# Projection and residual of a two-layer graph network in one pass of split-precision matmuls, with a changed start and end

### Which function is being tuned?

```python
x = layernorm(x + L0(x, adj))            # rows of 128 features
x = layernorm(x + L1(x, adj))
# L0: z = concat([x, (adj @ (x @ neigh_W.T)) / (adj.sum(1) + 1)]) @ lin_W.T
# L1: s*relu((adj @ x) @ W_agg) + (1-s)*x,  s = sigmoid(w)[:, None]
```

### What does the change do?

In row 0 the input x of a block is split into x1_hi and x1_lo, in the buffers that later hold the layer-1 features, and the two weights stand side by side as 256 columns, split too. Each chunk is then three fp32r matmuls of 256 columns (hi by hi, hi by lo, lo by hi), whose left half is h and whose right half is the residual. ScalarE copies the residual to SBUF, and the four fp32 matmuls at the turn of each row are gone. Beside that, both ends are rewritten: at the start the loads are issued in another order and from three queues, the first tile comes in two halves, TensorE does products on the identity ahead of and between the first steps, and the first tile's passes are ordered hi, lo, projection, adj_lo; at the end the two adj_hi passes of the last tile go in full width into the row's accumulator, only the adj_lo pass goes by halves, and the last two of four norms go to VectorE. The core of the diff:

```diff
-        placed.append((slot, loads[slot], free))
+        placed.append((slot, loads[slot] - (slot == 0), free))
...
+        with nc.sbuf_tensor("residual", [P, CHUNKS, FEAT], F32) as residual_sb:
+            pass
         x1_hi = sb("x1_hi", [P, CHUNKS, FEAT], F32R)
...
+        h_ps = ctx.enter_context(nc.psum_tensor("h_ps", [P, 2, TILE_CHUNKS, 2, FEAT], F32))
+        acc_partial = [h_ps[:, 1, 2 * n:2 * n + 2, :, :].rearrange("p c w f -> p (c w f)") for n in range(2)]
...
-            sp.dma_start(w_sb[:, :], w_nodes).then_inc(w_in, 16)
-            sp.dma_start(neigh_w[:, :], neigh_W).then_inc(weights_in, 16)
             sp.dma_start(lin_w[:, :, :], lin_WT).then_inc(weights_in, 16)
             sp.dma_start(x_cols[:, 0, :], xT[:, 0:BLOCK]).then_inc(x_in[0], 16)
+            for n in range(HALVES):
+                cols = slice(n * HALF_COLS, (n + 1) * HALF_COLS)
+                sp.dma_start(raw(0)[:, cols], adj_tiles[0, :, cols]).then_inc(first_in[n], 16)
             for p in range(len(JOBS)):
                 _, layer, b, tile, _ = job_of(p)
                 slot, _, free = PLACES[p]
-                if p + 1 < TILES:
-                    sp.dma_start(x_cols[:, p + 1, :], xT[:, (p + 1) * BLOCK:(p + 2) * BLOCK]).then_inc(x_in[p + 1], 16)
                 if free is not None and free[0] == "split":
                     sp.wait_ge(lo_made, free[1])
                 elif free is not None:
                     sp.wait_ge(tile_used, free[1])
-                sp.dma_start(raw(slot), adj_tiles[b * TILES + tile, :, :]).then_inc(tile_in[slot], 16)
+                if p:
+                    sp.dma_start(raw(slot), adj_tiles[b * TILES + tile, :, :]).then_inc(tile_in[slot], 16)
+                for t in (1, 2) if p == 0 else (p + 2,):
+                    if t < TILES:
+                        sp.dma_start(x_cols[:, t, :], xT[:, t * BLOCK:(t + 1) * BLOCK]).then_inc(x_in[t], 16)
...
+            def input_hi(t):
+                act.wait_ge(x_in[t], 16)
+                nc.scalar.copy(x1_hi_flat[:, t * BLOCK:(t + 1) * BLOCK], x_cols[:, t, :]).then_inc(x_hi_made, 1)
             def project_hi(t):
                 act.wait_ge(h_summed, t + 1)
-                src = h_ps[t % 2][:, :].rearrange("p (c f) -> p c f", c=TILE_CHUNKS)
-                nc.scalar.copy(h_hi[:, t * TILE_CHUNKS:(t + 1) * TILE_CHUNKS, 0:LAST],
-                               src[:, :, 0:LAST]).then_inc(h_hi_made, 1)
+                chunks = slice(t * TILE_CHUNKS, (t + 1) * TILE_CHUNKS)
+                nc.scalar.copy(h_hi[:, chunks, 0:LAST], h_ps[:, t % 2, :, 0, 0:LAST]).then_inc(h_hi_made, 1)
+            def residual(t):
+                act.wait_ge(h_lo_made, t + 1)
+                nc.scalar.copy(residual_sb[:, t * TILE_CHUNKS:(t + 1) * TILE_CHUNKS, :],
+                               h_ps[:, t % 2, :, 1, :]).then_inc(resid_made, 1)
...
+            def first_cast(n):
+                act.wait_ge(first_in[n], 16)
+                cols = slice(n * HALF_COLS, (n + 1) * HALF_COLS)
+                return nc.scalar.copy(adj_hi[:, 0, cols], raw(0)[:, cols])
+            input_hi(0)
+            first_cast(0).then_inc(first_hi_made, 1)
             project_hi(0)
-            for p in range(len(JOBS) + TAIL):
+            first_cast(1).then_inc(hi_made, 1)
+            residual(0)
+            input_hi(1)
+            input_hi(2)
+            for p in range(1, len(JOBS) + TAIL):
...
+                    if p < TILES:
+                        residual(p)
+                    if p + 2 < TILES:
+                        input_hi(p + 2)
...
-            for e in range(ENDS):
-                act.wait_ge(half_shift, e + 1)
-                for s in range(e * END_SUBS, (e + 1) * END_SUBS):
-                    done = nc.scalar.activation(stage[:, s, :], ybuf[:, s, :], ACT.Identity,
-                                                bias=shift[:, s:s + 1], scale=rstd[:, s:s + 1])
-                done.then_inc(half_normed, 1)
+            act.wait_ge(half_shift, 1)
+            for s in range(END_SUBS):
+                done = nc.scalar.activation(stage[:, s, :], ybuf[:, s, :], ACT.Identity, bias=shift[:, s:s + 1],
+                                            scale=rstd[:, s:s + 1])
+            done.then_inc(half_normed, 1)
...
+            dve.wait_ge(ident_made, 1)
+            dve.wait_ge(weights_in, 16)
+            nc.vector.tensor_tensor(first_w[:, 1, :], lin_w[:, 0, :], ident[:, :], ALU.add).then_inc(m_made, 1)
+            dve.wait_ge(g_copied, 1)
+            nc.vector.tensor_scalar(first_w[:, 0, :], g_raw[:, :], g_raw[:, LAST:FEAT], None, ALU.subtract).then_inc(g_shifted, 1)
+            dve.wait_ge(first_w_hi_made, 1)
+            nc.vector.tensor_tensor(first_w_lo, first_w_flat, first_w_hi.bitcast(F32),
+                                    ALU.subtract).then_inc(first_w_lo_made, 1)
...
+            def input_lo(t):
+                dve.wait_ge(x_hi_made, t + 1)
+                nc.vector.tensor_tensor(x1_lo_flat[:, t * BLOCK:(t + 1) * BLOCK], x_cols[:, t, :],
+                                        x1_hi_flat[:, t * BLOCK:(t + 1) * BLOCK].bitcast(F32), ALU.subtract).then_inc(x_lo_made, 1)
...
-                        nc.vector.tensor_tensor(y_flat[r % 2], resid[:, :], part_flat, ALU.add).then_inc(y_made, 1)
+                        dve.wait_ge(resid_made, b + 1)
+                        nc.vector.tensor_tensor(y[r % 2][:, :, :], residual_sb[:, nodes, :], part[:, :, :],
+                                                ALU.add).then_inc(y_made, 1)
...
+            def first_split(n):
+                cols = slice(n * HALF_COLS, (n + 1) * HALF_COLS)
+                return nc.vector.tensor_tensor(adj_lo[:, 0, cols], raw(0)[:, cols],
+                                               adj_hi[:, 0, cols].bitcast(F32), ALU.subtract)
+            input_lo(0)
+            dve.wait_ge(first_hi_made, 1)
+            first_split(0).then_inc(first_lo_made, 1)
             project_lo(0)
-            for p in range(len(JOBS) + TAIL):
+            dve.wait_ge(hi_made, 1)
+            first_split(1).then_inc(lo_made, 1)
+            input_lo(1)
+            input_lo(2)
+            for p in range(1, len(JOBS) + TAIL):
...
+                    if p + 2 < TILES:
+                        input_lo(p + 2)
...
-            dve.wait_ge(x1_lo_made, last + 1)
-            dve.wait_ge(out_made, BLOCKS - 2)
-            nc.vector.tensor_tensor(ybuf[:, :, :], x1_hi[:, nodes, :].bitcast(F32),
-                                    x1_lo[:, nodes, :].bitcast(F32), ALU.add).then_inc(residual_made, 1)
             dve.wait_ge(turned_made, LAST_ROW)
             dve.wait_ge(partial_loaded, 16 * sum(1 for c in LAYER1_ROWS if shared(c)))
-            dve.wait_ge(tile_used, LAST_JOB)
+            dve.wait_ge(hi_used, LAST_JOB + 1)
             nc.vector.tensor_tensor(sumT[:, :], acc[LAST_ROW % 2][:, :], partial_in[:, :], ALU.add).then_inc(sum_added, 1)
...
+            for s in range(END_SUBS, SUBS):
+                done = nc.vector.tensor_scalar(stage[:, s, :], ybuf[:, s, :], stats[:, s, 1:2], rstd[:, s:s + 1],
+                                               ALU.subtract, ALU.mult)
+            done.then_inc(end_normed, 1)
...
+            def warm(count):
+                for _ in range(count):
+                    nc.tensor.matmul(resid[:, 0:FEAT], ident[:, :], ident[:, :], start=True, stop=True)
...
+            pe.wait_ge(ident_made, 1)
+            warm(WARM[0])
+            pe.wait_ge(weights_in, 16)
+            pe.wait_ge(neigh_in, 16)
             nc.tensor.matmul(turned[:, 0:FEAT], neigh_w[:, :], lin_w[:, 1, :], start=True, stop=True).then_inc(g_summed, 1)
-            pe.wait_ge(g_shifted, 1)
+            warm(WARM[1])
+            pe.wait_ge(first_w_lo_made, 1)
             def project(t):
-                pe.wait_ge(x_in[t], 16)
                 if t >= 2:
+                    pe.wait_ge(resid_made, t - 1)
                     pe.wait_ge(h_lo_made, t - 1)
+                pe.wait_ge(x_lo_made, t + 1)
                 for s in range(TILE_CHUNKS):
-                    done = nc.tensor.matmul(h_ps[t % 2][:, s * FEAT:(s + 1) * FEAT], x_cols[:, t, s * P:(s + 1) * P],
-                                            g_w[:, :], start=True, stop=True)
+                    at = t * BLOCK + s * P
+                    for n, (stay, move) in enumerate(((x1_hi_flat, first_w_hi), (x1_hi_flat, first_w_lo), (x1_lo_flat, first_w_hi))):
+                        done = nc.tensor.matmul(h_ps[:, t % 2, s, :, :].rearrange("p w f -> p (w f)"), stay[:, at:at + P],
+                                                move, start=(n == 0), stop=(n == 2))
                 done.then_inc(h_summed, 1)
...
-                    pe.wait_ge(m_made, 1)
-                    for s in range(SUBS):
-                        nc.tensor.matmul(resid[:, s * FEAT:(s + 1) * FEAT], x_cols[:, b, s * P:(s + 1) * P], m_w[:, :],
-                                         start=True, stop=True)
...
+            warm(WARM[2])
```

(135 more changed lines are left out.)

### What did one profiled run look like?

How to read it: one execution, slowest core, us unless ns; L and a number is a source line. 1 busy time by engine, 2 the same in 40 slices (tenths; PEclk the granted TensorE clock), 3 DMA queues, 4 the chain that set the end, 5 groups by cost and what they waited for, 6 DMA issues and landing times.

```text
span 1467.0 us, 16523 instructions
## 1 busy us (share of the span) xinstructions
PE 1450.8 (99%) x6606; PEld 1206.7 (82%) x6606; DVE 1033.8 (70%) x739; ACT 875.1 (60%) x699; POOL 25.5 (2%) x55
## 2 busy tenths in 40 slices
PE   7999999999999999999999999999999999999997
PEld 6888888888888888888888888888888888888886
DVE  5887787577475665646464646445898989998997
ACT  5776666556455453535353535344778778777876
POOL 0000000000000000000000000000000000000000
PEclk9999999999999999999999999999999999999999
DMA  9999898787686776757575757567999999999990
GB/s 348 332 365 349 323 369 313 264 325 294 232 323 220 282 254 232 266 206 284 196 274 201 269 196 283 187 235 305 422 421 407 380 403 394 381 402 392 389 373 29
DMA packets 65451, 444.39 MB, mean 303 GB/s; under 512 B 7712, under 2 KB 8352, under 8 KB 13280
## 3 DMA queue, kind: packets, MB, share of 16 engines
q1 hardware_dynamic: 61776, 431.55, 77.6%
q0 software_dynamic: 3600, 11.80, 2.2%
HBM read 435.19 MB, written 8.13 MB: 302 GB/s over the span
## 4 chain that ended last, share of the span: by engine, by line
PE 96%; DMA 2%; DVE 1%; ACT 1%; issue 0%; SPq 0%; ACTq 0%; DVEq 0%
PE acc L617 24%; PE acc L611 24%; PE acc L612 24%; PE acc_partial L611 6%; PE acc_partial L617 6%; PE acc_partial L612 6%; DMA ring<-adj_tiles 2%; PE resid L554 1%; PE turned L564 1%; DVE adj_lo L490 1%; PE h_ps L543 1%; ACT adj_hi L369 1%; PE turned L559 0%; PE acc_partial L602 0%; ACT stage L391 0%
## 5 line engine op out<-in xcount | busy, mean ns | idle before, releaser
L490 DVE TENSOR_TENSOR adj_lo<-ring,adj_hi 128x2048 fp32r<-128x2048 f32 x304 | 696.0, 2290 | 385.0 <-ACT adj_hi L369 383.6
L369 ACT CAST adj_hi<-ring 128x2048 fp32r<-128x2048 f32 x304 | 581.8, 1914 | 493.0 <-PE acc_partial L612 281.7
L611 PE MATMUL acc<-adj_hi,h 128*128 128x512 f32 x1024 | 402.4, 393 | 3.7 <-ACT adj_hi L369 3.7
L612 PE MATMUL acc<-adj_hi,h 128*128 128x512 f32 x1024 | 399.8, 390 | 0.0
L617 PE MATMUL acc<-adj_lo,h 128*128 128x512 f32 x1024 | 274.7, 390 | 0.3 <-DVE adj_lo L490 0.2
L490 DVE TENSOR_TENSOR adj_lo<-late_ring,adj_hi 128x2048 fp32r<-128x2048 f32 x103 | 235.7, 2289 | 34.1 <-ACT adj_hi L369 33.3
L369 ACT CAST adj_hi<-late_ring 128x2048 fp32r<-128x2048 f32 x103 | 197.2, 1915 | 65.1 <-PE acc L612 50.9
L611 PE MATMUL acc<-adj_hi,x_hi 128*128 128x512 f32 x600 | 234.9, 391 | 0.0
L612 PE MATMUL acc<-adj_hi,x_lo 128*128 128x512 f32 x600 | 233.5, 389 | 0.0
L611 PEld LDWEIGHTS acc<-adj_hi,h 128*128 128x128 f32 x1024 | 192.8, 188 | 43.4 <-issue 4.2
L617 PEld LDWEIGHTS acc<-adj_lo,h 128*128 128x128 f32 x1024 | 191.8, 188 | 42.5 <-DVE adj_lo L490 2.4
(11 more groups left out here) (78 smaller groups left out, 400.9 us busy)
## 6 DMA issues: line engine op xcount, KB each, us to landing
ring<-adj_tiles SPq DMA_DIRECT2D x304, 1024.0 KB, 5.5
late_ring<-adj_tiles SPq DMA_DIRECT2D x103, 1024.0 KB, 7.7
x_cols<-xT SPq DMA_DIRECT2D x16, 256.0 KB, 7.8
partials<-stage POOLq DMA_DIRECT2D x15, 256.0 KB, 3.7
partial_in<-partials POOLq DMA_DIRECT2D x15, 256.0 KB, 7.2
out<-stage POOLq DMA_DIRECT2D x15, 256.0 KB, 6.3
out<-stage SPq DMA_DIRECT2D x2, 128.0 KB, 1.7
setup<-lin_WT SPq DMA_DIRECT2D x1, 128.0 KB, 2.3
```

Source lines behind the costliest of these rows:

```text
L369: nc.scalar.copy(adj_hi[:, p % HI_BUFS, :], raw(slot)).then_inc(hi_made, 1)
L490: nc.vector.tensor_tensor(adj_lo[:, p % LO_BUFS, :], raw(PLACES[p][0]), adj_hi[:, p % HI_BUFS, :].bitcast(F32), ALU.subtract).then_inc(lo_ ...
L611: nc.tensor.matmul(bank_[:, :], feat_hi[:, chunk + k, :], hi, start=(first and k == 0), stop=False)
L612: done = nc.tensor.matmul(bank_[:, :], feat_lo[:, chunk + k, :], hi, start=False, stop=False)
```

### How long did it take before?

| | |
|---|---|
| time, median of 3 runs | 1467.62 us (1467.46 to 1468.02) |
| profiled execution, time / span | 1469.43 us / 1467.0 us |
| TensorE (PE) busy | 1450.8 us, 99% of the span |
| VectorE (DVE) / ScalarE (ACT) busy | 1033.8 us (70%) / 875.1 us (60%) |
| split of a tile: adj_lo on VectorE / adj_hi on ScalarE, mean | 2290 ns / 1914 ns |
| TensorE's waits: for weights / first adj_hi / last adj_lo | 4.0 / 3.7 / 0.8 us |
| first product of a tile starts | 12.99 us |
| matmuls of 512 columns: distance of starts in a running row | 0.23 us |
| four norms of the last block on ScalarE, together | 1.65 us, from 1463.23 us |

### Did it help?

Change in run time: -0.24%.

The changed kernel took 1465.38 us (median of 21 runs, 1463.63 to 1467.49), the kernel before 1468.6 us in the same runs (1466.54 to 1471.85). The ratio is 0.9976, with a 95% interval of 0.9970 to 0.9982: faster by 0.24%, 3 to 4 us, where 1459 us had been forecast.

What follows compares the result with a forecast made beforehand. TensorE, busy for 99% of the span, was taken to bound the kernel. Gains of 7.1 us from projections and residuals, 0.4 us at the start and 1.4 us at the end summed to -8.9 us: 1459 us, range 1455 to 1463.

Steps and rivals of the forecast that it cites:

- The price of the new projection: Row 0: a projection with its residual, twelve matmuls of 256 columns, costs 1.44 us; thirteen projections add 7.2 us.
- The residual that goes: Before the transposes of each row: the residual's 0.89 us goes, sixteen times, 14.2 us saved.
- The added casts stay hidden: Row 0: ScalarE and VectorE each have some 3.7 us per tile, under TensorE's 4.17 us, so added work stays hidden.
- feared to take 5.3 us: Slower case, row 0: ordered waits make tiles take 5.3 us instead of 3.62, total 1474 us; chance of slower 0.04.
- The end: Last tile and norms: TensorE starts before adj_lo is ready and two of four norms move to VectorE, 1.4 us saved.
- The start: Ahead of the first projection: first tile comes earlier, splits of weights and x lengthen the chain; 0.4 us counted as gain.

### Why was the prediction right about the projection and wrong about the start?

The main cause of the measured outcome: the split projection and the new end gain about what was counted, and the rewritten start takes more than half of it back. With the old start and everything else new the kernel took 1460.39 us against 1468.8 us for the kernel before, 8.4 us faster, where the prediction's sum was 8.9; with the new start it was faster by 3.2 us (1465.38 against 1468.6). That 8.4 comes so near 8.9 is in part luck: some 1.0 us of it is a start that came earlier than before (second tile at 17.46 against 18.42 us), for a reason that the prediction did not have.

- **The price of the new projection: right.** Twelve matmuls of 256 columns were put at 1.44 us, from the 0.12 us apart of the last tile's products. The trace after has 1.43 us, and a tile of row 0 takes 4.18 us where 4.17 had been summed.
- **The residual that goes: right.** Each row was to save 0.89 us. At the first turn 1.24 us became 0.35 us. From the first to the last transpose of layer 0, fifteen turns, the kernel before takes 960.8 us and the kernel with the old start 947.8, 0.87 us less for each turn. The seven traces with the new projection spread from 945.9 to 949.5 us there, 0.75 to 0.99 us for a turn.
- **The added casts stay hidden: right.** A tile of row 0 was feared to take 5.3 us if casts and subtractions wait for each other; it takes 4.18. In the trace after, the waits listed for TensorE on VectorE and ScalarE from the second tile up to the closing turn sum to 0.5 us.
- **The end: a little high.** 1.4 us was counted. From the last turn of layer 1 before the closing one to the end the trace has 25.6 us before and 24.5 us after, 1.1 us; the other six traces with the new end have 24.5 to 24.6.
- **The start: the step that failed.** It said that the first tile comes earlier, that the splits lengthen the chain, and that 0.4 us is left as a gain, a term for which it gave no working. The first cast of the tile did come earlier (9.48 instead of 10.94 us), but its first product came 2.0 us later (14.97 instead of 12.99) and the second tile's first product 3.8 us later than before. That is 4.2 us off the forecast, of the 5.7 us by which the gain fell short. Two things were overlooked that runs show, and a third that the traces show.

First, the load of the node weights had been moved to GpSimd, and ScalarE waits for it ahead of the copy behind which all its splits stand. The sigmoid came at 6.46 us instead of 2.51, the copy at 8.03 instead of 4.85, and the first projection at 11.35. With that load on ScalarE's queue the second tile came 2.3 us earlier; with the load left alone and the sigmoid, with VectorE's work on it, put behind the splits the projection started at 7.72 us and the second tile again came 2.3 us earlier. The load by GpSimd alone does not do it: with the old order of loads and that load from GpSimd the sigmoid came at 3.84 us, and the kernel took 1460.24 us. The new order has the x block and both halves of the first tile issued by 2.56 us, where the old one issued the first tile from 2.59 us; that their packets hold the small load up was only argued.

Second, the new order puts the second projection into the middle of the first tile, and TensorE has too little to do while h and the halves of the tile are split. With the load on ScalarE's queue alone some 2.1 us between the first projection and the second tile went without useful work, an estimate from the starts in that trace: 0.9 us ahead of the first tile, and 0.4 us each ahead of its second half, the second projection and the second tile. With the load on ScalarE's queue and the second projection ahead of the first tile, the second tile came another 1.65 us earlier and the kernel took 1460.38 us, as with the old start. These two account for 4.0 of the 4.8 us by which the second tile came later than with the old start; the last 0.8 us stays open. In that last kernel the second block of x, which the new order requests behind the first tile, was first split at 10.65 us, after ScalarE had waited 2.0 us for it; no run tests whether this is the 0.8 us.

Third, VectorE's four operations on the sigmoid's result had been moved from the head of its program to just ahead of the split of x. From the copy of the weight product to the first projection it took 3.32 us with this order and 2.41 to 2.42 us in the three kernels without it, 0.9 us less. How much of this reaches the second tile no run shows by itself.

Half pace explains a part and not the whole: with the old start the first projection ran at half pace too (0.21 instead of 0.12 us for a matmul of 256 columns), and the second tile came earliest of all, at 17.46 us. With 16 more products on the identity in the gap, the first projection ran at 0.12 instead of 0.21 us for a matmul, the second tile came 1.7 us earlier, and the time, 1464.94 us, could not be told from the changed kernel's.

The two paces are seen in the kernel before as well: after its 3.7 us wait the first tile's products of 512 columns came 0.43 us apart, and 0.23 us apart later. With the load on ScalarE's queue the granted clock was 0.50 from 9 to 12 us, behind a wait of 4.15 us, and 1.00 from 15 to 18 us. The Trainium skill, "TensorE: Matmul & The Clock Gate", Part 1, has the array at 1.2 GHz when idle and at 2.4 GHz once busy; these traces agree.

### What carries over to other kernels?

Follow the first instruction of each engine's program when loads are moved: a load that nothing on the main path needs can still stand ahead of what the main path needs, in the order of an engine that waits for it. When heavier work fills a wait of the busiest engine, count also what the engine's pace gains by it; when the order is changed so that a tile can start earlier, check that the engine still has something to do while that tile is split. A change of several parts is best timed with one part undone, as a gain of 8 us and a loss of 5 us look like a small gain.

### What did the runs show of the hardware that was not expected?

- The same load of 32 KB took from issue to landing 1.7 and 1.8 us as SyncE's first load, 3.2 and 3.4 us as ScalarE's second, 2.6 us from GpSimd with the old order of loads and 4.7 to 5.2 us from GpSimd with the new one. The Trainium skill, "DMA: Bandwidth & Descriptors", section "SWDGE vs HWDGE vs iDMA", says that loads from GpSimd are described by software and those from SyncE or ScalarE by hardware with a faster setup, and that both share the engines. The 2.6 and 5.2 us of one and the same path show that the path alone does not set it.
- With the heavier projections the first tile ran faster. With the old start TensorE was busy from 7.13 to 12.2 us with two split projections and ran the first tile's products 0.23 us apart; in the kernel before it idled for 3.7 us ahead of that tile, and its first eight products came 0.43 us apart. The second tile came 1.0 us earlier, though the projections had grown; 0.2 us of this is the first product, which started at 12.77 instead of 12.99 us.
- The granted-clock column does not always show the slower pace: it has 1.00 for 10 to 15 us in the kernel before, where the products stand 0.43 us apart, the pace of 512 columns at the lower level of 1.2 GHz. The distance of the starts tells it. A wait of 1.6 us ahead of the first projection left its pace full (0.12 us apart), after products on the identity; waits of 4.15 and 5.22 us left it halved. In the run with the 1.6 us a wait of 2.0 us followed, and the pace halved only while the first tile ran, from about 13 us on.
